# Attention over a graph: the sums of a batch's third and fourth group, moved into the next batch's step

## The chip, the cores and the metric

The kernel runs on one core of a Trainium2 chip. Its time is the device time of one execution in microseconds (us). A core has five engines that run side by side and wait for each other through semaphores: TensorE (PE in the profile: matmuls into PSUM; its weight loads are PEld), VectorE (DVE), ScalarE (ACT), GpSimd (POOL, here the issuer of indirect DMAs) and SyncE (SP, issuer of plain DMAs).

## The reference, cut to what matters

The program is a graph network with two layers. The part at hand is the attention of its first layer, with 8 heads of 32 columns over 6250 nodes and 106250 edges:

```python
h = x @ W_h
s_dst = h @ a_h[:d]
s_src = h @ a_h[d:]
logits = jax.nn.leaky_relu(s_dst[e0] + s_src[e1], NEG_SLOPE)
m = jax.ops.segment_max(logits, e0, num_segments=n)
ex = jnp.exp(logits - m[e0])
denom = jax.ops.segment_sum(ex, e0, num_segments=n) + EPS
alpha = ex / denom[e0]
return jax.ops.segment_sum(alpha[:, None] * h[e1], e0, num_segments=n)
```

For each edge (e0, e1) the row `h[e1]` is fetched, weighted with the exponential of its logit, and summed into node e0.

## The kernel before, in words

The stage is `attend` (L1375). The edges were sorted by their node e0 before it, and stand in 928 tiles of 128 edges. 16 tiles are a batch (`BT`), so there are 58 batches; a pair of tiles belongs to one block of 128 nodes (`BP` = 8 pairs a batch), and four tiles are a group (`TGRP`), so a batch has four groups, counted from 0 in the code and called first to fourth here.

GpSimd (L1420 to L1427) fetches one tile after another with an indirect DMA: 128 rows of 264 floats (256 columns and 8 scores) into one of three buffers `got`. Ahead of each group it waits for `summed`: the sums of the same group three batches ago must be done, since they read that buffer.

The other engines go through steps. `step(q, ahead)` holds the second half of the work on batch q and the first half of that on batch ahead = q + 1. Each engine has its own order, written out by hand; an engine never overtakes its own waiting instruction. In a step:

- VectorE (L1647 on): `members` compares node numbers to make the 0/1 matrices `member` of the batch ahead, four of them (L1563). `running` scans for the running maximum (L1606). `logits` (L1586 to L1601) forms the logits minus the peak, `z`, for batch q. `rescale` (L1576, rows L1582 and L1583) multiplies the sums of the batch's first block by a factor, after a wait for the adds into it. `weigh` (L1568, row L1573) multiplies the fetched rows of one group by their exponentials. `flagged` (L1611 to L1614) and `peaks` (L1620 to L1638) find the maxima of the batch ahead, `ratio` (L1645 to L1649) the exponent of the next factor. `add` (L1551, row L1557) adds one group's two sums from PSUM to the totals of their blocks in SBUF, two adds.
- TensorE (L1474 on): look-ups for batch q (L1486, L1488), transposes for the batch ahead (L1496 to L1508), `total` (L1510, row L1519), which sums a group's rows by node: two sums of two matmuls each, which the profile shows as eight rows, and one product with `wv` for the maxima (L1530).
- ScalarE (L1436 on): the copy of the scores of the batch ahead, which is the instruction that waits for the gather (L1440), the exponentials (L1458, L1459), `floats` (L1434), which turns four matrices `member` into float32 `memberF` for TensorE, and copies.

What ties them around the change: `total` writes alternately to two PSUM buffers `ps_sum`, and its line `wait_past(pe, added, p - 1)` makes the sum with number p wait until VectorE has added the sum with number p - 2. `memberF` has two buffers too, so `floats` of a group waits for the sums two groups back. `weigh` waits for the exponentials, and `rescale` for all adds ahead of it in VectorE's order.

Of the kernel before, what the change touches and what calls it, by code (L numbers as in the profile page):

```python
# [41 lines left out]
BATCHES = TILES[0] // BT  # L42
# [1332 lines left out]
def attend(nc, k):  # L1375
# [5 lines left out]
    with Phase(nc, "attend") as ph:  # L1381
# [29 lines left out]
        GROUPS_IN = BT // TGRP  # L1411
# [5 lines left out]
        with nc.Block() as block:  # L1417
# [12 lines left out]
            def _(act):  # L1430
                def floats(q, j):
                    act.wait_ge(members_ok, q * GROUPS_IN + j + 1)
                    wait_past(act, summed, q * BP + j * 2 - 2)
                    nc.scalar.copy(memberF[j % 2][:, :, :], member[q % 2][:, j * TGRP:j * TGRP + TGRP, :]).then_inc(floats_ok, 1)  # L1434

                def step(q, ahead):  # L1436
# [13 lines left out]
                        wait_past(act, max_ps, ahead)  # L1450
                        nc.scalar.copy(wv[:, :, WIDE - 1], k.last[:, ahead * BT:ahead * BT + BT]).then_inc(flags_ok, 1)
                    if q is not None:
                        for j in range(2):
                            floats(q, j)
                        act.wait_ge(z_ok, q + 1)
                        if ahead is not None:
                            act.wait_ge(run_back, ahead + 1)
                        nc.scalar.activation(ps_exp, z[:, :, :].rearrange("p t h -> p (t h)"), ACT.Exp).then_inc(exp_ok, 1)  # L1458
                        nc.scalar.activation(got[q % 3][:, :, D:ROW], z[:, :, :], ACT.Exp).then_inc(exp_ok, 1)  # L1459
                    if ahead is not None:  # L1460
                        for b in range(2):
                            act.wait_ge(turned, ahead * 2 + b + 1)
                            wait_past(act, looked, ahead)
                            nc.scalar.copy(nodeT[:, b * 8:b * 8 + 8, :].rearrange("p t n -> p (t n)"), ps_n[b][:, :]).then_inc(nodes_ok, 1)
# [10 lines left out]
            def _(pe):  # L1475
                def step(q, ahead):
# [30 lines left out]
                        pe.wait_ge(run_ok, ahead + 1)  # L1507
                        nc.tensor.transpose(ps_score, run[:, :], k.ident[:, :]).then_inc(run_back, 1)  # L1508

                    def total(j):  # L1510
                        if j == 0:
                            pe.wait_ge(exp_ok, 2 * q + 2)
                        pe.wait_ge(weighed, q * GROUPS_IN + j + 1)
                        pe.wait_ge(floats_ok, q * GROUPS_IN + j + 1)
                        for u in range(2):
                            p = q * BP + j * 2 + u
                            wait_past(pe, added, p - 1)
                            for t in range(2):
                                last = nc.tensor.matmul(ps_sum[p % 2][:, 0:ROW], memberF[j % 2][:, u * 2 + t, :],  # L1519
                                                        got[q % 3][:, j * TGRP + u * 2 + t, :], start=(t == 0), stop=(t == 1))  # L1520
                            last.then_inc(summed, 1)

                    if q is not None:
                        total(0)
                    if ahead is not None:
                        pe.wait_ge(wv_ok, ahead + 1)
                        pe.wait_ge(flags_ok, ahead + 1)
# [3 lines left out]
                                                    start=True, stop=True, skip_group_check=True)  # L1531
                        last.then_inc(max_ps, 1)
                    if q is not None:
                        for j in range(1, GROUPS_IN):
                            total(j)

                parts(step)

# [1 line left out]
            def _(dve):  # L1540
# [110 lines left out]
                def step(q, ahead):  # L1651
                    if ahead is not None:
                        for j in range(GROUPS_IN):
                            members(ahead, j)
                    if q is not None and q:
                        add(q - 1, GROUPS_IN - 1)
                    if ahead is not None:
                        running(ahead)
                    if q is not None:
                        logits(q)  # L1660
                        rescale(q)
                        weigh(q, 0)
                    if ahead is not None:
                        flagged(ahead)
                    if q is not None:
# [7 lines left out]
                        add(q, 1)  # L1673
                    if ahead is not None:
                        ratio(ahead)
                    if q is not None:
                        add(q, 2)

                parts(step)
                add(BATCHES - 1, GROUPS_IN - 1)  # L1680


def route(nc, k):
# [995 lines left out]
```

## Time and profile before

| what | us |
|---|---|
| median of 3 runs (lowest, highest) | 6895.43 (6891.4, 6907.19) |
| the profiled execution | 6888.07 |
| its span, first to last instruction | 6886.4 |
| TensorE, VectorE, GpSimd busy over the whole span | 3567.3, 3656.3, 4367.4 |
| the attention stage, from its first gather to its last add | 1531.9 to 2806.6 |

The attention stage is somewhat under a fifth of the span. No engine is busy all the time over the whole span, so the table can't tell what a step waits for. That is read in the stage itself: which engine has no holes in its order there, and which wait ends last.

### The profile page before, as it was taken

What the parts mean: (1) busy time and instruction counts of PE and PEld (TensorE: products, weight loads), DVE (VectorE), ACT (ScalarE), POOL (GpSimd) and SP (SyncE); (2) the same over time, 40 slices, a digit from 0 to 9 for tenths busy, and PEclk for the clock granted to TensorE, in tenths of its full rate; (3) what the DMA queues carried; (4) which work ended last, traced back from release to release, by engine and by line L of the source; (5) the groups of instructions that cost most, each with busy time, mean ns of one, the idle gap of its engine ahead of it and who ended that gap; (6) DMA issues with size and microseconds to landing.
All of it is one profiled execution on the core that took longest, in us unless ns stands there. A gap on an engine that the chain in (4) does not pass through costs nothing. (4 is left out here: it accounts for less than half of the span.)

```text
span 6886.4 us, 74725 instructions
## 1 busy us (share of the span) xinstructions
PE 3567.3 (52%) x17399; PEld 2532.3 (37%) x17399; DVE 3656.3 (53%) x9705; ACT 838.9 (12%) x2337; POOL 4367.4 (63%) x4425
## 2 busy tenths in 40 slices
PE   3355887835666666257980563333332333333365
PEld 1123643224444444145650343333332333333233
DVE  8998558997888888720118542222223222222701
ACT  0000320002222222121110320000000000000110
POOL 0476777767777777567764237777775777776122
PEclk9885989557877787558995865555555555555577
DMA  1000110004433336202220001111122111113013
GB/s 48 1 1 7 39 38 3 1 11 107 107 104 102 102 104 93 54 30 77 75 63 28 16 15 26 26 26 26 26 25 29 25 25 26 26 26 24 10 63 91
DMA packets 261520, 296.35 MB, mean 43 GB/s; under 512 B 124714, under 2 KB 194662, under 8 KB 261334
## 3 DMA queue, kind: packets, MB, share of 16 engines
q0 software_dynamic: 159136, 209.82, 14.9%
q1 hardware_dynamic: 102198, 84.30, 4.0%
q8 instruction: 86, 1.41, 0.1%
q14 instruction: 100, 0.82, 0.0%
HBM read 243.86 MB, written 49.95 MB: 43 GB/s over the span
## 5 line engine op out<-in xcount | busy, mean ns | idle before, releaser
L1325 POOL DMA_INDIRECT conv_got<-gcn_table,conv_slot x1760 | 1721.8, 978 | 695.4 <-issue 535.5
L509 POOL DMA_INDIRECT sorted<-row,slot x1515 | 1535.8, 1014 | 904.6 <-issue 494.2
L1352 PE MATMUL conv_ps_sum<-conv_got,conv_member 128*128 128x64 f32 x3520 | 864.1, 427 | 1457.0 <-DMA conv_got<-gcn_table,conv_slot 1457.0
L1352 PEld LDWEIGHTS conv_ps_sum<-conv_got,conv_member 128*128 128x128 f32 x3520 | 784.0, 328 | 1537.1 <-issue 1494.9
L1367 DVE TENSOR_TENSOR work<-work,conv_ps_sum 128x64 f32 x1760 | 384.2, 218 | 1654.0 <-PE conv_ps_sum L1352 1527.7
L1426 POOL DMA_INDIRECT attend_got<-hs,other x928 | 902.3, 972 | 330.5 <-issue 262.3
L1519 PE MATMUL attend_ps_sum<-attend_got,attend_memberF 128*128 128x264 f32 x1856 | 629.3, 501 | 432.9 <-DVE attend_got L1573 237.0
L1519 PEld LDWEIGHTS attend_ps_sum<-attend_got,attend_memberF 128*128 128x128 f32 x1856 | 443.2, 250 | 568.2 <-issue 274.5
L1340 ACT COPY conv_slot<-other 128x4 int32 (+1 forms) x440 | 84.2, 193 | 2211.1 <-DMA conv_got<-gcn_table,conv_slot 2133.8
L1344 DVE TENSOR_TENSOR conv_member<-ramp,local 128x512 f32<-128x512 f32 x440 | 311.8, 709 | 0.1
L1573 DVE TENSOR_TENSOR attend_got<-attend_got,attend_ps_scan 128x1024 f32<-128x1024 f32 x232 | 277.1, 1215 | 2.0
L1557 DVE TENSOR_TENSOR work<-work,attend_ps_sum 128x264 f32 x464 | 197.9, 427 | 116.7 <-PE attend_ps_sum L1519 88.7
L501 PE MATMUL rank_ps_slot<-rank_place,ident 125*125 125x512 f32 (+1 forms) x392 | 170.5, 559 | 142.1 <-DVE rank_place L464 141.8
L1944 PE MATMUL experts_ps_y<-experts_w,experts_hT 128*128 128x256 f32 (+1 forms) x1024 | 224.7, 380 | 0.8 <-ACT experts_hT L1958 0.8
L1935 PE MATMUL experts_ps_h<-experts_xT,experts_w 128*128 128x489 f32 x512 | 215.9, 580 | 1.4 <-DVE experts_xT L1968 1.4
L1944 PEld LDWEIGHTS experts_ps_y<-experts_w,experts_hT 128*128 128x128 f32 (+1 forms) x1024 | 188.4, 185 | 33.1 <-ACT experts_hT L1958 1.5
L2510 POOL DMA_INDIRECT finish_got<-chosen_out,source x49 | 48.0, 979 | 238.1 <-PEq L2503 223.5
L360 PE MATMUL l_ps_turn<-ident,l_xn 128*128 128x128 f32 x196 | 41.7, 298 | 293.9 <-DVE l_xn L304 292.9
L458 DVE TENSOR_TENSOR_SCAN rank_upto<-rank_ps_ramp,rank_in_block 125x850 f32<-125x850 f32 x98 | 188.1, 1919 | 0.1
L1968 DVE COPY experts_xT<-experts_ps_x 128x489 f32<-128x489 f32 x32 | 19.9, 663 | 299.7 <-PE experts_ps_x L1926 299.7
L1434 ACT CAST attend_memberF<-attend_member 128x512 f32<-128x512 bf16 x232 | 137.7, 617 | 303.7 <-PE attend_ps_sum L1519 303.7
L1828 POOL DMA_INDIRECT chosen_rows<-work,choose_place x49 | 53.6, 1094 | 184.3 <-DVE choose_place L2485 169.7
(523 smaller groups left out, 6193.2 us busy)
## 6 DMA issues: line engine op xcount, KB each, us to landing
conv_got<-gcn_table,conv_slot POOLq DMA_INDIRECT x1760, 2.4
sorted<-row,slot POOLq DMA_INDIRECT x1515, 2.1
experts_w<-in_L_ffn_w SPq DMA_DIRECT2D x16, 1024.0 KB
attend_got<-hs,other POOLq DMA_INDIRECT x928
X<-in_x SPq DMA_DIRECT2D x2, 6144.0 KB
expert_rows<-route_zero SPq DMA_DIRECT2D x1, 7808.0 KB, 26.3
hs<-l_rows SPq DMA_DIRECT2D x48, 132.0 KB
experts_x<-expert_rows SPq DMA_DIRECT2D x16, 384.0 KB
```

The costliest lines, as they stand in the source:

```text
L458: v.tensor_tensor_scan(w.upto[b % 2][:, :], w.all_ones, w.in_block[b % 3][:, :], 0.0, ALU.mult, ALU.add).then_inc(self.upto_ok, 1)
L509: pool.indirect_dma_start(out=k.graph[n].slots, out_offset=bass.IndirectOffsetOnAxis(ap=k.slot[n][:, c:c + 1], axis=0), in_=k.row[n][:, c: ...
L1325: pool.indirect_dma_start(out=self.got[b][:, j, :], out_offset=None, in_=self.table, in_offset=bass.IndirectOffsetOnAxis(ap=self.slot[b][: ...
L1344: return self.nc.vector.tensor_tensor(self.member[b][:, :, :], self.k.ramp[:, 0:P].unsqueeze(1).to_broadcast([P, TGRP, P]), self.graph.loc ...
L1352: last = self.nc.tensor.matmul(ps_sum[j][:, 0:self.width], self.member[b][:, j, :], self.got[b][:, j, :], start=True, stop=True)
L1367: self.nc.vector.tensor_tensor(into, into, ps_sum[j][:, 0:self.width], ALU.add).then_inc(self.adding, 1)
L1426: pool.indirect_dma_start(out=got[q % 3][:, t, :], out_offset=None, in_=k.hs, in_offset=bass.IndirectOffsetOnAxis(ap=g.other[:, q * BT + t ...
L1519: last = nc.tensor.matmul(ps_sum[p % 2][:, 0:ROW], memberF[j % 2][:, u * 2 + t, :], got[q % 3][:, j * TGRP + u * 2 + t, :], start=(t == 0) ...
L1557: v.tensor_tensor(into, into, ps_sum[p % 2][:, 0:ROW], ALU.add).then_inc(added, 1)
L1573: v.tensor_tensor(rows, rows, by, ALU.mult).then_inc(weighed, 1)
L1935: last = nc.tensor.matmul(ps_h[f % 2][:, 0:width], sw1[s][:, c, f * P:(f + 1) * P], xT[:, c, :], start=(c == 0), stop=(c == DC - 1))
L1944: last = nc.tensor.matmul(ps_y[m % 2][0:n, 0:D], hT[:, f, at:at + n], sw2[s][:, f, :], start=(f == 0), stop=(f == FC - 1))
```

## The change

The third and fourth group of batch q are no longer summed in step q but in step q + 1. On TensorE they stand behind the look-ups and transposes of that step, ahead of the first group of batch q + 1. On VectorE all four adds stand behind the first `weigh` of that step, and `rescale` behind them. On ScalarE the two exponentials now come ahead of the first two `floats`. The last step takes its own third and fourth group at its end. No instruction on the data is added or removed. Line numbers of TensorE behind L1519 grow by 3, those of VectorE by 5.

```diff
--- before.py
+++ after.py
@@ -1450,13 +1450,13 @@
                         wait_past(act, max_ps, ahead)
                         nc.scalar.copy(wv[:, :, WIDE - 1], k.last[:, ahead * BT:ahead * BT + BT]).then_inc(flags_ok, 1)
                     if q is not None:
-                        for j in range(2):
-                            floats(q, j)
                         act.wait_ge(z_ok, q + 1)
                         if ahead is not None:
                             act.wait_ge(run_back, ahead + 1)
                         nc.scalar.activation(ps_exp, z[:, :, :].rearrange("p t h -> p (t h)"), ACT.Exp).then_inc(exp_ok, 1)
                         nc.scalar.activation(got[q % 3][:, :, D:ROW], z[:, :, :], ACT.Exp).then_inc(exp_ok, 1)
+                        for j in range(2):
+                            floats(q, j)
                     if ahead is not None:
                         for b in range(2):
                             act.wait_ge(turned, ahead * 2 + b + 1)
@@ -1507,7 +1507,7 @@
                         pe.wait_ge(run_ok, ahead + 1)
                         nc.tensor.transpose(ps_score, run[:, :], k.ident[:, :]).then_inc(run_back, 1)
 
-                    def total(j):
+                    def total(q, j):
                         if j == 0:
                             pe.wait_ge(exp_ok, 2 * q + 2)
                         pe.wait_ge(weighed, q * GROUPS_IN + j + 1)
@@ -1520,8 +1520,11 @@
                                                         got[q % 3][:, j * TGRP + u * 2 + t, :], start=(t == 0), stop=(t == 1))
                             last.then_inc(summed, 1)
 
+                    if q:
+                        for j in range(2, GROUPS_IN):
+                            total(q - 1, j)
                     if q is not None:
-                        total(0)
+                        total(q, 0)
                     if ahead is not None:
                         pe.wait_ge(wv_ok, ahead + 1)
                         pe.wait_ge(flags_ok, ahead + 1)
@@ -1531,8 +1534,10 @@
                                                     start=True, stop=True, skip_group_check=True)
                         last.then_inc(max_ps, 1)
                     if q is not None:
-                        for j in range(1, GROUPS_IN):
-                            total(j)
+                        total(q, 1)
+                    if q == BATCHES - 1:
+                        for j in range(2, GROUPS_IN):
+                            total(q, j)
 
                 parts(step)
 
@@ -1652,14 +1657,15 @@
                     if ahead is not None:
                         for j in range(GROUPS_IN):
                             members(ahead, j)
-                    if q is not None and q:
-                        add(q - 1, GROUPS_IN - 1)
                     if ahead is not None:
                         running(ahead)
                     if q is not None:
                         logits(q)
+                        weigh(q, 0)
+                        if q:
+                            for j in range(2, GROUPS_IN):
+                                add(q - 1, j)
                         rescale(q)
-                        weigh(q, 0)
                     if ahead is not None:
                         flagged(ahead)
                     if q is not None:
@@ -1673,11 +1679,10 @@
                         add(q, 1)
                     if ahead is not None:
                         ratio(ahead)
-                    if q is not None:
-                        add(q, 2)
 
                 parts(step)
-                add(BATCHES - 1, GROUPS_IN - 1)
+                for j in range(2, GROUPS_IN):
+                    add(BATCHES - 1, j)
 
 
 def route(nc, k):
```

VectorE's order from the row of `z` (L1601) of one step on, before. `work` is the table of totals, L1582 and L1583 are the rescale, L1573 is a weighting, L1611 the start of the flags; an ISA row is a computed address:

```order
L1601 TENSOR_TENSOR attend_z<-attend_y 128x128
L1582 ISA
L1582 TENSOR_TENSOR work<-work,attend_factor 128x256
L1583 ISA
L1583 TENSOR_TENSOR work<-work,attend_factor 128x8
L1573 TENSOR_TENSOR attend_got<-attend_got,attend_ps_scan 128x4x256
L1611 TENSOR_TENSOR attend_runE<-attend_ps_scan,last 128x128
```

The same place after the change (L1606 is `z`, L1578 the weighting, L1562 the adds, L1587 the rescale):

```order
L1606 TENSOR_TENSOR attend_z<-attend_y 128x128
L1578 TENSOR_TENSOR attend_got<-attend_got,attend_ps_scan 128x4x256
L1562 ISA
L1562 TENSOR_TENSOR work<-work,attend_ps_sum 128x264
L1562 ISA
L1562 TENSOR_TENSOR work<-work,attend_ps_sum 128x264
L1562 ISA
L1562 TENSOR_TENSOR work<-work,attend_ps_sum 128x264
L1562 ISA
L1562 TENSOR_TENSOR work<-work,attend_ps_sum 128x264
L1587 ISA
L1587 TENSOR_TENSOR work<-work,attend_factor 128x256
```

Behind the first weighting four adds follow each other, with nothing between them but addresses. The rescale comes after them. At the end of a step VectorE's order was, before:

```order
L1649 TENSOR_TENSOR attend_two<-attend_two 128x8
L1557 ISA
L1557 TENSOR_TENSOR work<-work,attend_ps_sum 128x264
L1557 ISA
L1557 TENSOR_TENSOR work<-work,attend_ps_sum 128x264
L1563 TENSOR_TENSOR attend_member<-ramp_b,local 128x512 x4
L1557 ISA
L1557 TENSOR_TENSOR work<-work,attend_ps_sum 128x264
L1557 ISA
L1557 TENSOR_TENSOR work<-work,attend_ps_sum 128x264
L1606 SCALAR_TENSOR_TENSOR attend_run<-attend_freshF,attend_ps_scan 128x128
```

The first row is the end of the ratio; the adds around the four comparisons (L1563), ahead of the scan (L1606), are the ones that have moved.

TensorE's order from the transpose of the scores (L1496) on, before; a sum of 128x264 is one matmul, four of them a group:

```order
L1496 MATMUL attend_ps_scan<-ident,attend_scores 128x128
L1497 MATMUL attend_ps_scan<-fresh,spread 128x128
L1503 MATMUL attend_ps_n<-ident_b,attend_member 128x128 x16
L1508 MATMUL attend_ps_scan<-ident,attend_run 128x128
L1519 MATMUL attend_ps_sum<-attend_got,attend_memberF 128x264 x4
L1530 MATMUL attend_ps_max<-attend_wv,attend_member 128x17 x16
L1519 MATMUL attend_ps_sum<-attend_got,attend_memberF 128x264 x12
```

And after:

```order
L1496 MATMUL attend_ps_scan<-ident,attend_scores 128x128
L1497 MATMUL attend_ps_scan<-fresh,spread 128x128
L1503 MATMUL attend_ps_n<-ident_b,attend_member 128x128 x16
L1508 MATMUL attend_ps_scan<-ident,attend_run 128x128
L1519 MATMUL attend_ps_sum<-attend_got,attend_memberF 128x264 x12
L1533 MATMUL attend_ps_max<-attend_wv,attend_member 128x17 x16
L1519 MATMUL attend_ps_sum<-attend_got,attend_memberF 128x264 x4
```

Eight matmuls of the previous batch now stand behind the transpose of the running maxima (L1508), ahead of the four of the first group; behind the product for the maxima only four are left, and the next step's look-ups (from L1478) follow them.

## Rows read from the trace of the kernel before

**Rows 1.** Busy time by stretch, early in the stage: stretch, length, busy time (rows), clock, DMA share, GB/s

```profile
1600.00:1700.00 100.00, 65.08 (x462) 50.39 (x463) 84.90 (x239) 25.99 (x62) 76.23 (x79) 0.80 0.41 107
```

**Rows 2.** Timeline of VectorE, `z` of batches 1 and 52: start, us, engine, line

```profile
1598.68 0.29 DVE L1601 TENSOR_TENSOR attend_z<-attend_y 128x128 f32<-128x128 f32 x1
...
2680.58 0.29 DVE L1601 TENSOR_TENSOR attend_z<-attend_y 128x128 f32<-128x128 f32 x1
```

**Rows 3.** Timeline of VectorE, one step from `z` to `z`

```profile
2383.85 0.29 DVE L1601 TENSOR_TENSOR attend_z<-attend_y 128x128 f32<-128x128 f32 x1
2384.06 0.42 DVE L1582 TENSOR_TENSOR work<-work,attend_factor 128x256 f32 x1
...
2384.59 1.22 DVE L1573 TENSOR_TENSOR attend_got<-attend_got,attend_ps_scan 128x1024 f32<-128x1024 f32 x1
...
2386.53 2.35 DVE L1573 TENSOR_TENSOR attend_got<-attend_got,attend_ps_scan 128x1024 f32<-128x1024 f32 x2
2388.79 0.42 DVE L1557 TENSOR_TENSOR work<-work,attend_ps_sum 128x264 f32 x1
2389.92 0.43 DVE L1557 TENSOR_TENSOR work<-work,attend_ps_sum 128x264 f32 x1 [0.71 <-PE attend_ps_sum L1519]
2390.27 0.28 DVE L1620 COPY attend_tile_max<-attend_ps_max 128x128 f32<-128x128 f32 x1
...
2394.83 0.42 DVE L1557 TENSOR_TENSOR work<-work,attend_ps_sum 128x264 f32 x1
2395.47 0.43 DVE L1557 TENSOR_TENSOR work<-work,attend_ps_sum 128x264 f32 x1 [0.21 <-DVE work L1557]
...
2397.96 2.49 DVE L1563 TENSOR_TENSOR attend_member<-ramp_b,local 128x512 bf16<-128x512 bf16 x4
2400.36 0.42 DVE L1557 TENSOR_TENSOR work<-work,attend_ps_sum 128x264 f32 x1
...
2401.34 0.41 DVE L1606 TENSOR_TENSOR_SCAN attend_run<-attend_freshF,attend_ps_scan 128x128 f32<-128x128 f32 x1
...
2404.38 0.29 DVE L1601 TENSOR_TENSOR attend_z<-attend_y 128x128 f32<-128x128 f32 x1
```

**Rows 4.** Timeline of TensorE in the same step

```profile
2385.91 3.86 PE L1519 MATMUL attend_ps_sum<-attend_got,attend_memberF 128*128 128x264 f32 x8 [4.30 <-DVE attend_got L1573]
...
2390.04 2.04 PE L1519 MATMUL attend_ps_sum<-attend_got,attend_memberF 128*128 128x264 f32 x8
2395.40 4.16 PE L1519 MATMUL attend_ps_sum<-attend_got,attend_memberF 128*128 128x264 f32 x16 [3.32 <-DVE work L1557]
...
2401.81 0.33 PE L1508 MATMUL attend_ps_scan<-ident,attend_run 128*128 128x128 f32 x1 [0.35 <-DVE attend_run L1606]
```

**Rows 5.** Timeline of ScalarE in the same step

```profile
2384.18 0.28 ACT L1458 ACTIVATE attend_ps_scan<-attend_z 128x128 f32<-128x128 f32 x1 [2.65 <-DVE attend_z L1601]
...
2392.18 0.62 ACT L1434 CAST attend_memberF<-attend_member 128x512 f32<-128x512 bf16 x1 [1.69 <-PE attend_ps_sum L1519]
...
2397.10 0.28 ACT L1440 COPY attend_scores<-attend_got 128x128 f32<-128x128 f32 x1
```

**Rows 6.** Two stretches of the same step, TensorE's granted clock behind the busy times

```profile
2384.00:2386.00 2.00, 0.09 (x1) 0.12 (x1) 1.97 (x5) 1.82 (x4) 1.60 (x2) 0.50 0.50 133
...
2390.00:2392.00 2.00, 2.00 (x16) 1.47 (x12) 1.83 (x9) 0.49 (x1) 1.65 (x2) 0.98 0.18 38
```

**Rows 7.** Timeline of TensorE in the step from 2126.39: third and fourth group

```profile
2137.94 5.27 PE L1519 MATMUL attend_ps_sum<-attend_got,attend_memberF 128*128 128x264 f32 x16 [2.59 <-DVE work L1557]
```

**Rows 8.** Timeline of ScalarE: the copy of the last batch's scores

```profile
2769.52 0.30 ACT L1440 COPY attend_scores<-attend_got 128x128 f32<-128x128 f32 x1 [8.74 <-DMA attend_got<-hs,other]
```

**Rows 9.** Timeline of VectorE, the stage's end: the last two `z`, the last add

```profile
2773.91 0.29 DVE L1601 TENSOR_TENSOR attend_z<-attend_y 128x128 f32<-128x128 f32 x1
...
2794.16 0.29 DVE L1601 TENSOR_TENSOR attend_z<-attend_y 128x128 f32<-128x128 f32 x1
...
2806.13 0.43 DVE L1557 TENSOR_TENSOR work<-work,attend_ps_sum 128x264 f32 x1 [0.46 <-PE attend_ps_sum L1519]
```

## The prediction

> **What bounds the kernel now.** I read the busy times by stretch first, then the step's start times over the whole attention stage, then the timeline of one step engine by engine, and last the stage's end.
>
> The change touches the attention stage alone, which runs from 1531.9 us to 2806.6 us of the span. It is 58 steps, one for each batch of 16 tiles. In its first hundreds of microseconds GpSimd issues 79 gathers in 100 us [rows 1]; a batch has 16, so GpSimd alone would need 16 x 100 / 79 = 20.25 us a step. The reader is to keep that number for comparison with the steps.
>
> The start of the row that writes `z` (the last of the logits) marks a step. It was at 1598.68 for batch 1 and at 2680.58 for batch 52 [rows 2]: 1081.9 us for 51 steps, or 21.21 us each. So a step is longer than GpSimd needs, by 1 us: it isn't what sets most of them, but it isn't far. In the step that starts at 2383.85 VectorE has hardly a hole: from one `z` to the next, at 2404.38, are 20.53 us, and the longest idle time in it is 0.71 [rows 3]. VectorE's own order is the chain, and TensorE adds to it through the waits of the adds (L1557). TensorE idles 4.30 and 3.32 us in the same step [rows 4]. That step is a good one. In the one that starts at 2126.39 the 16 rows of the third and fourth group take 5.27 us in place of 4.16 [rows 7, 4]; the adds behind them come later, and that is where steps of 21 to 22 us come from.
>
> **The change part by part.** I take offsets from `z` of the good step (2383.85 = 0), and let a step of the new order begin there too.
>
> 1. *Two pairs of adds leave the end of the step.* Groups three and four were added around the comparisons, one pair each. The pair at 2400.36 holds VectorE until 2401.34, 0.98 us [rows 3], and the other is the same two instructions. Together -1.96.
>
> 2. *The first weighting now stands directly behind the logits.* It needs the exponentials of ScalarE, which start at 0.33 and take 0.28 [rows 5]. Before, the rescale ran in that time: it starts at 0.21, and the weighting at 0.74 [rows 3]. Now VectorE waits for the exponentials, to about 0.70. Bounds: 0.61, their end, and 0.80. So -0.04 here, and the rescale, which was free, must be paid: 0.74 - 0.21 = +0.53.
>
> 3. *Four adds now stand between the first weighting and the rescale.* A weighting takes 1.13 (the two from 2386.53 to 2388.79 [rows 3]), so the first add starts at 0.70 + 1.13, about 1.84. Its sums are there: TensorE's transpose of the running maxima starts 2.57 us ahead of the next `z` and takes 0.33 [rows 4], so the third group's eight rows start at -2.24, and finish at -0.2 at full clock (2.04 for eight [rows 4]) or at 1.6 at half clock (3.86). The fourth group's sums aren't there. There are two PSUM buffers, so its first half may start only when the first add has emptied one. TensorE starts 0.57 us behind an add's start (2394.83 to 2395.40 [rows 3, 4]): at 2.41. Four rows take a quarter of 4.16, that is 1.04. From TensorE's start to the first reader of eight rows are 2.14 us (2390.04 to ScalarE's 2392.18 [rows 4, 5]) for rows of 2.04 or so, so a latency of about 0.13 comes on top. VectorE finds the first half at 2.41 + 1.17 = 3.58 (it was ready at 1.84 + 2 x 0.64 = 3.12), and the second half at 4.60. The rescale reads what the last add wrote and waits for it; an add followed by such a wait takes 0.64 (2394.83 to 2395.47), so the rescale starts at 5.24. From 1.84 to 5.24 are +3.40. This is the term on which the forecast rests: 1.96 us of adds leave, 3.40 come back, since they now alternate with TensorE over two buffers with nothing of VectorE's put between them.
>
> 4. *The wait inside the adds of the first group goes.* The first group's sums are on TensorE right behind the fourth's, from 4.5 to 6.6, while VectorE rescales, makes flags and weighs. Its two adds took from 2388.79 to 2390.27, 1.48, with 0.71 idle [rows 3]; now 0.98. So -0.50. That is what the change gains in a good step.
>
> 5. *Look-ups and transposes come earlier on TensorE.* They waited behind groups three and four; now they follow the second group. VectorE didn't wait for them in the good step, and the comparisons ahead of them hide them in the new order too: the copy of the scores starts 1.63 us behind the second group's second add (2395.47 to 2397.10 [rows 3, 5]), and the comparisons take 2.4 (2397.96 to 2400.36). I cost this at nothing. If the cover went, each late microsecond would be one of the step.
>
> 6. *The order on ScalarE.* Exponentials ahead of the two casts: the casts have 3 us until TensorE needs the first one at 4.5. Nothing.
>
> 7. *GpSimd.* Gathers into the third and fourth quarter of a buffer wait for sums that now end at about -0.2 and 4.6 of the next step. The fourth quarter, four gathers of 100 / 79 us, is then issued by 4.6 + 5.1 = 9.7, and the scores of that batch are copied at offset 16.7 (the second group's second add starts at 15.0 by the sums above, plus 1.63). 7 us are left for the landing. Nothing in the steps ruled by VectorE.
>
> The sum for a step with TensorE at full clock behind the weighting: 20.53 - 1.96 - 0.04 + 0.53 + 3.40 - 0.50 = 21.96.
>
> **The clock.** After 4.30 us idle the eight rows take 3.86, and the granted clock is 0.50 there; it is 0.98 by 2390 to 2392, and eight rows take 2.04 [rows 4, 6]. That is the 1.2 and the 2.4 GHz level. In the new order the second group's sums run from 9.4 (0.57 behind the first group's first add, at 5.24 + 0.53 for the rescale, 0.81 for the flags, 2386.53 less 2384.59 and 1.13, and 2.26 for two weightings: 8.8) to 11.5, and from there to the transposes at 17 TensorE has only the look-ups, so I expect the third group's eight rows to run at 1.2 GHz as the first group's do now. That costs nothing (1.6 is still ahead of 1.84), and it puts nearly unbroken work ahead of the fourth group, as 3.86 us of it now stand ahead of the 2.04. So I take the fourth group at full clock. The other end: both its halves at half clock, 1.93 each in place of 1.04, +1.8, a step of 23.7. With a small share of such halves I take 22.0 a step, range 21.6 to 22.6.
>
> The Trainium skill ("TensorE: Matmul & The Clock Gate", section "Why this matters for your kernels") asks for no idle gaps over about 3 us between bursts of matmuls. By that rule alone the new order, whose longest holes I work out as 2.5 and 3.0 us, would never fall to the lower clock. The trace speaks against taking it to the letter: 2.59 us of idle stand ahead of rows that are slow [rows 7]. By the rule the step would be 21.96, by the rows 22.0 or somewhat more, so the sum barely moves.
>
> **The sum.** The 51 steps from batch 1 to 52: 51 x 22.0 = 1122.0 against 1081.9, +40.1. The last three batches are held by their gathers: ScalarE waits 8.74 us for the last one [rows 8]. These steps hide VectorE's longer order, but start later, because the gathers' last two groups get their buffers later; between 0 and the issue of one group (5.1 us), I take 3.0. The last full step: +1.8 (22.0 against 20.25, the last two rows of `z`, 2773.91 and 2794.16 [rows 9]). Behind the last `z` the last add starts at 11.97 now [rows 9]. In the new order the second group's adds start at 10.2 and 10.9 (15.0 less 3.4 for the peaks, which the last step doesn't have, and less the flags), and the four behind them come at TensorE's pace of 0.95 or so each, the last at about 14.7: +2.7. Together 40.1 + 3.0 + 1.8 + 2.7 = +47.6. The profiled execution took 6888.07 us (span 6886.4); it becomes 6935.7. The median of the runs is 6895.43, 7.4 above; I forecast 6895.43 + 47.6 = 6943.
>
> **The rivals.**
>
> *The waits go and the step falls to GpSimd's pace (faster).* For it: TensorE's idle of 3.3 us ahead of groups three and four goes, and the slow steps with it; VectorE's busy time fits. A step would be 20.25 to 20.45, the stage 51 x (21.21 - 20.35) = 44 us shorter, less some 5 for the later start of the last gathers: about 6856. Against it: the four adds need sums that can't exist before the add two places ahead, and the rescale has lost its cover. 9%.
>
> *Even.* The slow steps now lose 0.7 us on average over a good one (21.21 against 20.53). If the fourth group's waits were 0.7 to 0.9 us shorter than I work out (TensorE starting nearer to the end of an add), a step would be 21.1 to 21.3 and the time 6898 to 6908. 7%.
>
> *The half clock stays (slower still).* Both halves of group four at 1.2 GHz in each step: 51 x (23.7 - 21.21) = 127, with the tail 7030. For it: TensorE's work between 11.5 and 17 is thin. Against: the eight slow rows ahead. 4%.
>
> *Gathers come too late.* The sums of group three and four free their buffers up to 8 us later. If landing took over 7 us, ScalarE would wait for it in each step; each microsecond beyond is 51 us in all. Inside the 4% above; a mild form is inside my range.
>
> **How the numbers follow.** Forecast slower by my sum: 80%, time 6943. The spread: 0.3 us a step either way is 15 us, the clock's share another 15, the tail 4. With the even case's upper end and half of the clock case, 6910 to 6978. A run of this kernel can't tell less than about 0.2% (14 us) from no change. Faster 9%, same 7%, slower 84%.
>
> **What would show it.** In the new profile a step of the good kind is 21.9 to 22.0 us between rows of `z`. Ahead of the third and fourth of the four adds VectorE waits 0.6 us or so each for TensorE; ahead of the weighting about 0.5 for ScalarE; the 0.71 ahead of the first group's second add is gone. GpSimd's wait for TensorE grows to 1.5 us a step. TensorE's 4.30 us idle is gone and its idle behind the third group is about 2.5 or less. I'm wrong if steps are under 21.3, if the fourth group's rows run at 1.93 for four (then I'm too low), or if ScalarE's copy of the scores waits for DMA in the middle of the stage.

## The result

The changed kernel takes 6959.43 us in the median of 4 runs (6951.72 to 6973.77), the kernel before 6893.41 (4 runs): ratio 1.0097, 95% interval 1.0073 to 1.0121. It is 66 us slower; 48 were forecast. In a later comparison the ratio was 1.0111 (1.0094 to 1.0127).

Absolute times of the whole program differ between chips and runs by more than the effects here: what lies behind the attention stage took 4076 to 4104 us in the profiles of one group of runs and 4160 to 4180 in another. So below I give the ratio, and beside it two numbers of the profile that the rest of the program doesn't touch: the mean step from `z` of batch 1 to `z` of batch 52, and the start of the stage's last add, called the stage end below. Before they are 21.21 us and 2806.13 [rows 2, 9]; after, on VectorE's timeline:

```profile
1597.91 0.29 DVE L1606 TENSOR_TENSOR attend_z<-attend_y 128x128 f32<-128x128 f32 x1
...
2736.05 0.29 DVE L1606 TENSOR_TENSOR attend_z<-attend_y 128x128 f32<-128x128 f32 x1
...
2834.67 0.29 DVE L1606 TENSOR_TENSOR attend_z<-attend_y 128x128 f32<-128x128 f32 x1
...
2853.58 0.29 DVE L1606 TENSOR_TENSOR attend_z<-attend_y 128x128 f32<-128x128 f32 x1
...
2870.08 0.43 DVE L1562 TENSOR_TENSOR work<-work,attend_ps_sum 128x264 f32 x1 [0.46 <-PE attend_ps_sum L1519]
```

1138.14 us for 51 steps, 22.32 each; the last add starts at 2870.08, 63.95 later than before. The profiled execution took 6973.77, 85.7 over that of before; the 22 us beyond the stage lie in parts that the change doesn't touch. The changed kernel's second profile doesn't have them (stage end 2871.59, execution 6953.32).

A step with TensorE at full clock behind the weighting, VectorE (answers to [rows 3]; L1578 is the weighting, L1562 the adds, L1587 the rescale):

```profile
2466.33 0.29 DVE L1606 TENSOR_TENSOR attend_z<-attend_y 128x128 f32<-128x128 f32 x1
2466.97 1.22 DVE L1578 TENSOR_TENSOR attend_got<-attend_got,attend_ps_scan 128x1024 f32<-128x1024 f32 x1 [0.35 <-ACT attend_ps_scan L1456]
2468.11 0.42 DVE L1562 TENSOR_TENSOR work<-work,attend_ps_sum 128x264 f32 x1
2468.74 0.43 DVE L1562 TENSOR_TENSOR work<-work,attend_ps_sum 128x264 f32 x1 [0.21 <-DVE work L1562]
2469.95 0.43 DVE L1562 TENSOR_TENSOR work<-work,attend_ps_sum 128x264 f32 x1 [0.78 <-PE attend_ps_sum L1519]
2470.84 0.43 DVE L1562 TENSOR_TENSOR work<-work,attend_ps_sum 128x264 f32 x1 [0.46 <-PE attend_ps_sum L1519]
2471.48 0.43 DVE L1587 TENSOR_TENSOR work<-work,attend_factor 128x256 f32 x1 [0.21 <-DVE work L1562]
...
2475.08 0.42 DVE L1562 TENSOR_TENSOR work<-work,attend_ps_sum 128x264 f32 x1
2475.72 0.43 DVE L1562 TENSOR_TENSOR work<-work,attend_ps_sum 128x264 f32 x1 [0.21 <-DVE work L1562]
```

And TensorE in this step (answers to [rows 4]):

```profile
2468.68 3.87 PE L1519 MATMUL attend_ps_sum<-attend_got,attend_memberF 128*128 128x264 f32 x16 [1.76 <-DVE work L1562]
2472.97 0.56 PE L1533 MATMUL attend_ps_max<-attend_wv,attend_member 128*128 128x17 bf16 x16 [0.42 <-DVE attend_wv L1619]
2475.65 3.38 PE L1519 MATMUL attend_ps_sum<-attend_got,attend_memberF 128*128 128x264 f32 x8 [2.12 <-DVE work L1562]
...
2483.74 2.21 PE L1503 MATMUL attend_ps_n<-ident_b,attend_member 128*128 128x128 bf16 x16
```

From `z` (2466.33) the first add starts at 1.78, the third at 3.62 after 0.78 idle, the fourth at 4.51 after 0.46, the rescale at 5.15. Forecast were 1.84, 3.58, 4.60 and 5.24. The first group's adds no longer wait for TensorE: 0.21 in place of 0.71. The next `z` is at 2488.25: 21.92 us.

But not all steps are so. Of the 51, 39 take 21.68 to 22.39 us and 12 take 23.40 to 23.62. One of the 12 starts at 2442.82. VectorE, then TensorE, then its clock in 2 us stretches (the column behind the busy times):

```profile
2442.82 0.29 DVE L1606 TENSOR_TENSOR attend_z<-attend_y 128x128 f32<-128x128 f32 x1
...
2447.16 0.43 DVE L1562 TENSOR_TENSOR work<-work,attend_ps_sum 128x264 f32 x1 [1.50 <-PE attend_ps_sum L1519]
2448.92 0.43 DVE L1562 TENSOR_TENSOR work<-work,attend_ps_sum 128x264 f32 x1 [1.33 <-PE attend_ps_sum L1519]
...
2466.33 0.29 DVE L1606 TENSOR_TENSOR attend_z<-attend_y 128x128 f32<-128x128 f32 x1
```

```profile
2440.53 2.68 PE L1519 MATMUL attend_ps_sum<-attend_got,attend_memberF 128*128 128x264 f32 x8
2445.16 5.49 PE L1519 MATMUL attend_ps_sum<-attend_got,attend_memberF 128*128 128x264 f32 x16 [1.95 <-DVE work L1562]
```

```profile
2443.00:2445.00 2.00, 0.21 (x1) 0.00 (x0) 1.65 (x3) 1.02 (x3) 1.21 (x2) 1.00 0.23 68
2445.00:2447.00 2.00, 1.83 (x5) 1.50 (x6) 0.45 (x2) 0.00 (x0) 1.65 (x2) 0.61 0.41 106
```

The third group's eight rows took 2.68 us here, so they ran partly at full clock. TensorE then sat idle for 1.95 us, and the mean clock fell from 1.00 in one 2 us stretch to 0.61 in the next: sixteen rows (fourth group and first group of the next batch) took 5.49 us, not 3.87. VectorE waits 1.50 and 1.33 us.

The 12 long steps can be told by their third group. In all 12 its rows took 2.51 to 2.74 us and TensorE idled 1.89 to 2.12 behind them; in the other 39 they took 2.16 to 2.46 (idle 2.17 to 2.47) or 2.79 to 3.73 (idle 0.78 to 1.84), and the fourth group ran at full clock. So longer idle times than those of the long steps did no harm: the length of the hole alone doesn't decide.

### The profile page after: what moved, and what is told of

It is laid out like the page before. It is cut to its first block and busy times, and to the rows that moved or that the text cites. A ratio compares the mean times of both kernels' runs of the same rounds, so it can differ in the third digit from the quotient of the medians.

```text
span 6972.1 us, 74667 instructions
## 1 busy us (share of the span) xinstructions
PE 3624.8 (52%) x17399; PEld 2547.5 (37%) x17399; DVE 3675.7 (53%) x9705; ACT 844.2 (12%) x2337; POOL 4380.4 (63%) x4425
## 5 line engine op out<-in xcount | busy, mean ns | idle before, releaser
L1519 PE MATMUL attend_ps_sum<-attend_got,attend_memberF 128*128 128x264 f32 x1856 | 584.6, 475 | 220.0 <-DVE work L1562 215.6
L1519 PEld LDWEIGHTS attend_ps_sum<-attend_got,attend_memberF 128*128 128x128 f32 x1856 | 420.5, 238 | 342.7 <-DVE attend_got L1578 245.9
L1578 DVE TENSOR_TENSOR attend_got<-attend_got,attend_ps_scan 128x1024 f32<-128x1024 f32 x232 | 277.2, 1216 | 20.1 <-ACT attend_ps_scan L1456 20.1
L1562 DVE TENSOR_TENSOR work<-work,attend_ps_sum 128x264 f32 x464 | 198.2, 427 | 131.7 <-PE attend_ps_sum L1519 94.3
```

Of the source, the lines that this page charges most:

```text
L1562: v.tensor_tensor(into, into, ps_sum[p % 2][:, 0:ROW], ALU.add).then_inc(added, 1)
L1578: v.tensor_tensor(rows, rows, by, ALU.mult).then_inc(weighed, 1)
```

## Experiments

All were compared with the kernel before on their own chip. Where nothing else is said, they are edits of the changed kernel.

**ScalarE's order alone** (on the kernel before: the exponentials moved ahead of the first two casts).

> The kernel before with ScalarE's order of the changed one alone: the two exponentials ahead of the first two casts. All theories: no change, within 0.2%, mean step 21.2; the casts are needed only behind the first weighting.

Ratio 0.9990 (0.9981 to 1.0000), mean step 21.16, stage end 2801.86. That is no change beyond 0.2%, as expected.

**The four adds apart, in pairs.**

```diff
                         weigh(q, 0)
                         if q:
-                            for j in range(2, GROUPS_IN):
-                                add(q - 1, j)
+                            add(q - 1, 2)
+                        weigh(q, 1)
+                        if q:
+                            add(q - 1, 3)
                         rescale(q)
...
-                        weigh(q, 1)
```

> The changed kernel, with the four adds on VectorE apart: first weighting, adds of the third group, second weighting, adds of the fourth group, rescale. My theory (the four adds wait for TensorE because the two PSUM buffers let only one pair be ahead): the second weighting, 1.13 us, fills the waits of 0.78 and 0.46, so a step at full clock falls from 21.9 to about 20.9 and one with the fourth group at half clock from 23.5 to about 22.3; median near 6900, that is 55 to 60 below the changed kernel. Rival (the buffers of the gathers come free too late, or ScalarE's new order sets the step): both stay as they are, and the time stays at 6950 to 6960.

Ratio 0.9965 (0.9954 to 0.9976); again, under a second label, 0.9982 (0.9973 to 0.9992). Mean step 20.79 in both, stage end 2791.68 and 2792.17. So this kernel beats the one before, and its stage is 78 us shorter than the changed one's, more than the 55 to 60 expected: its good steps are 20.7 and not 20.9, and only 4 steps are long in place of 12. VectorE, from the first pair to the rescale:

```profile
1845.04 0.29 DVE L1606 TENSOR_TENSOR attend_z<-attend_y 128x128 f32<-128x128 f32 x1
...
1847.80 1.21 DVE L1578 TENSOR_TENSOR attend_got<-attend_got,attend_ps_scan 128x1024 f32<-128x1024 f32 x1
1848.93 0.42 DVE L1562 TENSOR_TENSOR work<-work,attend_ps_sum 128x264 f32 x1
1849.56 0.43 DVE L1562 TENSOR_TENSOR work<-work,attend_ps_sum 128x264 f32 x1 [0.21 <-PE attend_ps_sum L1519]
1850.20 0.43 DVE L1587 TENSOR_TENSOR work<-work,attend_factor 128x256 f32 x1 [0.21 <-DVE work L1562]
```

The second weighting stands where the 0.78 and 0.46 of idle time were, and the rescale starts at 5.16, as in the changed kernel: 1.13 us of work have become free. The steps of 23.5 us are gone; four remain between 22.1 and 22.5, each with the fourth group at the lower clock. The rival, by which step and time would stay as they were, is refuted.

The second label's expectation:

> The kernel with the adds apart in pairs once more, to stand beside the single adds on one chip: stage end at 2790 to 2793, 0.2 to 0.35% under the kernel before.

**The rescale ahead of the first weighting.**

```diff
-                    wait_past(dve, added, q * BP)
+                    wait_past(dve, added, q * BP - 4)
...
+                        rescale(q)
                         weigh(q, 0)
                         if q:
                             for j in range(2, GROUPS_IN):
                                 add(q - 1, j)
-                        rescale(q)
```

This kernel leaves out the rescale's wait for the last four adds of the previous batch, so its totals differ; it serves to measure the cover alone.

> The changed kernel, with the rescale ahead of the first weighting again, and its wait for the adds of the previous batch shortened to those of its first two groups; the factor is then applied ahead of two groups of the batch before, so totals differ. My theory (the rescale lost its cover): it runs in the time of the exponentials again, 0.53 and the wait of 0.21 behind the last add go, a step falls by 0.75 to 0.8, 51 steps give 38 to 41 us: median about 6920. Rival (TensorE's pace behind the weighting sets the step, and the rescale is hidden anyway): the time stays within 10 us of 6959.

Its 33 steps with the fourth group at full clock take 21.19 in the mean, where those 39 of the changed kernel take 21.94: 0.75 less, as worked out. The mean of all 51 fell only by 0.5, to 21.82, since the fourth group was slow in 18 steps (22.60 to 23.37) in place of 12. The stage ends at 2841.26, 29 us ahead of the changed kernel where 38 to 41 were expected. Ratio 1.0061 (1.0044 to 1.0077). The cover is worth 0.75 us a step; the clock takes a third of it back.

**Only the fourth group moved.**

```diff
-                            for j in range(2, GROUPS_IN):
-                                add(q - 1, j)
+                            add(q - 1, 3)
                         rescale(q)
...
                     if ahead is not None:
                         ratio(ahead)
+                    if q is not None:
+                        add(q, 2)
```

(TensorE's sums and the last step move in the same way; those lines are left out here.)

> Half of the change: only the fourth group's sums and adds move into the next step, behind the first weighting; the third group stays in its own step, its adds behind the ratio. My theory: a good step is 20.5 - 0.98 + 1.28 + 0.53 - 0.04 - 0.5 = 20.8 us, since both buffers hold finished sums when the adds come and VectorE waits for nothing there; slow steps come from the third group as before. Median 6895 to 6910. Rival (moving any group costs, since the rescale and the gathers' buffers then come late): about half of the 66 us of the whole change, 6925 to 6930.

Good steps take 20.62 to 20.75 (20.8 expected), but there are only 12 of them; most take 21.9 to 22.5. Mean 21.83, stage end 2837.22, ratio 1.0026 (1.0016 to 1.0036). The ratio is 18 us, a little over my 0 to 15; the stage end is 31 us later than before, which is the rival's number. TensorE in a step of 21.95:

```profile
2190.09 2.06 PE L1519 MATMUL attend_ps_sum<-attend_got,attend_memberF 128*128 128x264 f32 x8 [2.80 <-DVE work L1561]
...
2195.32 3.53 PE L1519 MATMUL attend_ps_sum<-attend_got,attend_memberF 128*128 128x264 f32 x8 [2.12 <-DVE work L1561]
2200.78 2.86 PE L1519 MATMUL attend_ps_sum<-attend_got,attend_memberF 128*128 128x264 f32 x8 [1.92 <-DVE work L1561]
```

The sums of the first group now come after 2.80 us idle at full clock, and the second and third group's after it are slow (3.53 and 2.86 in place of 2.04). Over all steps it is the third group that tells them apart: in 14 steps its rows took 2.02 us and the step 20.62 to 21.02; in the other 37 they took 2.76 to 3.86 and the step 21.50 to 23.07. In the kernel before, the rows of the third and fourth group were slow in 29 steps. So I had the mechanism of the adds right and missed that the move changes which rows are slow, and how often; the rival's number came by the clock, not by late buffers or the rescale, which the good steps hold too.

**The look-ups four times over.** The loop over the look-ups (L1484) runs over `list(range(BT)) * 4`.

> The changed kernel, with TensorE's look-ups done four times over (same operands, same place), 2.4 us more of work in the stretch in which it has little else. My theory (the steps of 23.5 us are those in which the fourth group's rows run at 1.2 GHz, because TensorE did little in the stretch before): the clock stays up or returns sooner, the 13 or so long steps go, median about 6938 (13 x 1.6 = 21 less). Rival (the long steps have another cause, such as a late gather): no gain, or a loss if the longer look-ups delay the transposes: 6960 to 6980.

Mean step 22.28, stage end 2866.64, ratio 1.0080 (1.0063 to 1.0096): next to nothing gained. My expectation was half wrong. The clock did come back sooner, in about half of the steps: in 27 of 51 the third group's rows took 1.95 to 1.97 us, full clock, where in the changed kernel they never took less than 2.16. But that did not keep it up. TensorE, in the step from 2112.85:

```profile
2110.44 1.95 PE L1519 MATMUL attend_ps_sum<-attend_got,attend_memberF 128*128 128x264 f32 x8
2115.19 5.49 PE L1519 MATMUL attend_ps_sum<-attend_got,attend_memberF 128*128 128x264 f32 x16 [2.80 <-DVE work L1562]
```

The third group was done sooner, the hole behind it grew to 2.80 us, and the fourth group was slow. So it went in 18 of those 27 steps. In all, 20 steps had a slow fourth group in place of 12, most of them somewhat shorter (22.4 to 23.6): more long steps, each shorter, and the mean stayed. The next expectation still says that the fourfold look-ups left the rows behind them at half clock. I had read that in the steps about 2180, where the transposes took 1.91 at half clock; over all steps it doesn't hold.

**Dense work in the same place.**

```diff
+                        for _ in range(44):
+                            nc.tensor.matmul(ps_max[:, 272:400], k.ident_b[:, :], k.ramp_b[:, 0:P],
+                                             start=True, stop=True, skip_group_check=True)
```

> The changed kernel with 44 dense matmuls (128 columns each, into unused columns of PSUM) ahead of the look-ups of each step, in the stretch that holds little work; they take about 2.5 us at full clock and end before the transposes. The fourfold look-ups, 24 columns each, left the rows behind them at half clock and the mean step at 22.3. If half clock at the fourth group makes the long steps, and thin matmuls don't count as work for the clock, dense ones keep it up: the transposes take 1.1 us again, the 12 steps of 23.5 us go, mean step 21.9 to 22.0, stage 15 to 20 us shorter than the changed kernel's. Rival (the clock at the fourth group doesn't hang on this stretch): mean step still 22.3.

The clock did come back, and it got worse: mean step 23.15, 31 steps over 22.8, stage end 2909.47, ratio 1.019 (1.0137 to 1.0243). TensorE:

```profile
2201.75 4.50 PE L1485 MATMUL attend_ps_max<-ramp_b,ident_b 128*128 128x128 bf16 x44 [1.62 <-issue]
...
2207.09 1.06 PE L1506 MATMUL attend_ps_n<-ident_b,attend_member 128*128 128x128 bf16 x16
...
2208.30 1.95 PE L1522 MATMUL attend_ps_sum<-attend_got,attend_memberF 128*128 128x264 f32 x8
2213.05 3.24 PE L1522 MATMUL attend_ps_sum<-attend_got,attend_memberF 128*128 128x264 f32 x7 [2.79 <-DVE work L1565]
```

The transposes take 1.06 and the third group 1.95, both at full clock. So TensorE is done sooner, idles 2.79 us ahead of the fourth group, and that one is slow. So it was in 40 of the 51 steps; in 10 the same hole of 2.79 us left the clock up. From the 22nd step on, 26 steps in a row take 23.80 to 24.19 us. A small part of that is the added work itself: the 44 matmuls took 4.50 us here, not 2.5, the look-ups and transposes came late, and VectorE waited 0.44 us ahead of its scan, which it doesn't in the changed kernel. This refutes my picture that a clock kept up ahead of the step is enough.

**Dense work behind the third group.** The same matmul, 8 times, between `total(q - 1, 2)` and `total(q - 1, 3)`.

> The changed kernel with 8 dense matmuls (128 columns, into unused columns of PSUM) between the third group's sums and the fourth's, where TensorE waits for the first add. In its trace all 12 steps of 23.4 us and more, of 51, have 1.89 to 2.12 us idle there, behind a third group that ran partly at full clock (2.5 to 2.7 us for eight rows), and the others have mostly less. If the idle time itself drops the clock for the fourth group, the 8 matmuls (0.45 to 0.9 us) cut it to about 1.4 and nearly all long steps go: mean step 21.9 to 22.0, stage end about 2852. Rival (the hole ahead of it doesn't matter, only the stretch before the transposes): mean still 22.3. A third outcome: with the third group wholly at half clock they end behind the first add and delay the fourth group, at most 0.2 us a step.

No step over 22.30, mean 21.91, stage end 2849.98, ratio 1.0071 (1.0054 to 1.0088). TensorE:

```profile
2362.45 2.66 PE L1519 MATMUL attend_ps_sum<-attend_got,attend_memberF 128*128 128x264 f32 x8
2364.95 0.61 PE L1526 MATMUL attend_ps_max<-ramp_b,ident_b 128*128 128x128 bf16 x8
2367.08 3.87 PE L1519 MATMUL attend_ps_sum<-attend_got,attend_memberF 128*128 128x264 f32 x16 [1.52 <-DVE work L1565]
```

The third group's 2.66 us are the case that was always slow in the changed kernel (2.51 to 2.74, 12 of 12 steps). Here 9 steps have it, and in all of them, as in the other 42, the fourth group ran at full clock. The hole is 1.52 us behind the added work, in place of 1.95 to 1.97. 0.6 us of useless work a step take 20 us off the stage, which is the size of the long steps (12 x 1.6 = 19). So the long steps come from the hole between a third group of that length and the fourth, and a little work in it takes them away. Whether the shorter idle time or the work does it isn't shown: two steps still have 1.96 and 2.01 us idle right ahead of the fourth group, and are fast.

**GpSimd held back** (on the kernel before).

```diff
-                            pool.wait_ge(summed, (q - 3) * BP + t // 2 + 2)
+                            pool.wait_ge(summed, (q - 3) * BP + t // 2 + 2 if t < 8 else (q - 2) * BP + t // 4 - 1)
```

> The kernel before, in which GpSimd holds the gathers of a batch's third and fourth group until the next step's first group is half or wholly summed, which is as late as the changed kernel frees these buffers, or later; nothing else is changed. My theory (late buffers cost nothing in the steps that VectorE rules, and something between 0 and 5 us at the stage's end, where the gathers themselves are slow): the first 12 steps, held by GpSimd, may lose a little, the stage ends 3 to 8 us later, time +0 to +0.15%. Rival (late buffers are a large part of the change's loss): the copy of the scores waits for DMA in the middle of the stage, +20 to +40 us.

The copy of the scores did wait in the middle of the stage (waiter, releaser, total us, times, longest; from 1600 to 2740):

```profile
ACT attend_scores L1440 <- DMA attend_got<-hs,other: 162.3, 53, 9.1
```

Most of these waits end ahead of what VectorE needs: the mean step grew by 0.13 to 21.34 and the stage end by 13.9 to 2819.98, more than the 3 to 8 expected and less than the rival's 20. But the ratio, 1.0058 (1.0041 to 1.0074), is 40 us, four times my 0.15% and at the upper end of the rival's range; the stage in the profile has only 14 of them. The profiled execution was the fastest of the four, 6897.48 against 6912.62 to 6923.95; where the rest comes from stays open, so this run doesn't refute the rival. In the changed kernel this copy waits only at both ends of the stage, so the edit holds the gathers longer than the change does. Better evidence is the kernel with the adds apart: it frees the same buffers as late as the changed kernel, and is faster than the kernel before.

**The changed kernel once more.**

> The changed kernel itself, as a companion on this chip for the other kernels of this call: about 0.9 to 1.0% over the kernel before, mean step 22.3, last add of the stage at about 2870 us.

1.0111 (1.0094 to 1.0127), mean step 22.32, stage end 2871.59, again 12 steps over 23.4.

**The adds apart, singly.** `add` gets a third argument that picks one of a group's two adds.

```diff
+                        if q:
+                            add(q - 1, 2, (0,))
                         weigh(q, 0)
                         if q:
-                            for j in range(2, GROUPS_IN):
-                                add(q - 1, j)
-                        rescale(q)
+                            add(q - 1, 2, (1,))
+                        weigh(q, 1)
+                        if q:
+                            add(q - 1, 3, (0,))
                     if ahead is not None:
                         flagged(ahead)
                     if q is not None:
-                        weigh(q, 1)
-                        weigh(q, 2)
+                        if q:
+                            add(q - 1, 3, (1,))
+                        weigh(q, 2)
+                        rescale(q)
                         add(q, 0)
```

> Both groups moved as in the change, but the four adds stand singly between other work on VectorE: add, first weighting, add, second weighting, add, flags, add, third weighting, rescale, then the first group's adds. My theory: the first add runs in the time of the exponentials, no add waits for TensorE even at half clock, VectorE's chain falls to about 19.6 us and GpSimd's gathers set the step: 20.3 to 20.5 us in nearly all steps, stage end near 2775, median 0.45 to 0.6% under the kernel before. Rival (a step can't get under 20.5 to 20.8 for another reason, as with the adds spread in pairs): like that one, 0.35% under.

Ratio 0.9971 (0.9958 to 0.9983), and as a second label, beside the pairs on one chip, 0.9957 (0.9940 to 0.9974). Mean step 20.53 and 20.51, stage end 2776.76 and 2775.61. The stage end is as expected; the first ratio, 0.29% under, is short of my 0.45 to 0.6% and fits the rival's 0.35%, and the steps spread from 19.4 to 21.6. VectorE waits for TensorE for 1.7 us in all from 1600 to 2740, and for 54.7 us ahead of its scan, on a chain that starts with the gathers. GpSimd itself waits only 24.1 us for freed buffers, so the gathers are the limit (second label):

```profile
ACT attend_scores L1440 <- DMA attend_got<-hs,other: 100.1, 53, 8.9
...
DVE attend_run L1611 <- ACT attend_freshF L1443: 54.7, 52, 8.0
...
POOL attend_got L1426 <- PE attend_ps_sum L1519: 24.1, 41, 6.8
...
DVE work L1562 <- PE attend_ps_sum L1519: 1.7, 9, 0.2
```

The second label's expectation:

> The kernel with the adds apart singly once more: stage end at 2775 to 2779, 0.3 to 0.5% under the kernel before, and 10 to 15 us under the pairs.

The stage ends 16.6 us ahead of the pairs' and 30.5 ahead of the kernel before. By stage end and median this is the best version found; the intervals of the two ratios on that chip just touch.

## Why the prediction was right, and where it was off

The direction, the cause and the good step were right. One term, the clock's share in the mean step, was too small. By its own steps:

1. Two pairs of adds leave, the weighting waits for the exponentials (to 0.64; 0.70 forecast), four adds alternate with TensorE over two buffers, the rescale is no longer covered, the 0.71 us wait goes: all five are in the trace at the forecast offsets within 0.1 us, and the 39 steps with TensorE at full clock behind the weighting take 21.94 in the mean (21.96 forecast). The adds in pairs show the alternation, the rescale ahead of the weighting shows the cover.

2. The look-ups and ScalarE's order at nothing: right; ScalarE's order was tested alone, the look-ups' place wasn't.

3. The clock: the term that was too small, and a reason that didn't hold. I took the third group wholly at half clock, 3.86 us, with nearly unbroken work ahead of the fourth. Only 6 of 51 steps were so (3.72 to 3.73). In the others the clock came back within the third group, its rows took 2.16 to 3.32, and TensorE idled 0.8 to 2.5 us ahead of the fourth. That the fourth group still ran at full clock in 39 steps was partly luck. In the 12 with 2.51 to 2.74 us for the third group it fell. So I took 22.0 as the mean and it was 22.32: 51 x 0.32 = 16 us, all that the forecast lacked in the stage (63.95 against 47.6). By the other end of my range, 23.7 for a step with both halves slow, the 12 long steps at 23.54 were sized right; I had their share too small.

The trace disagrees, at the hole of 1.95 us shown above and at those of 2.79 and 2.80 us in the kernels with more work ahead of the transposes, with what the Trainium skill ("TensorE: Matmul & The Clock Gate", section "Why this matters for your kernels") asks for, no idle gaps over about 3 us between bursts: by it none of these rows would be slow.

4. The stage's end, forecast 3.0 + 1.8 + 2.7 = 7.5: from `z` of batch 52 to the last add it is 134.03 against 125.55, +8.5. The sum is near by luck, for by parts I was wrong: +5.3 up to `z` of batch 56, -1.3 for the last full step (18.91; it has no comparisons and no scan, which I had counted), and +4.5 behind the last `z` (16.50 against 11.97; its fourth group was at half clock, with waits of 1.75 and 1.33).

5. GpSimd: no copy of the scores waited for DMA in the middle of the changed stage, as forecast. GpSimd's own waits for freed buffers grew to 2.3 us a step (117.4 us in the 51 steps), more than the 1.5 forecast, and cost nothing there. Holding the gathers back on purpose cost 14 us of stage in the profile, 40 us in the timed runs.

The rival "the step falls to GpSimd's pace" was wrong for this order and nearly right for another: with the same two groups moved and the adds apart singly, a step is 20.5 us (20.25 to 20.45 by the rival) and the stage 30 us shorter (39 by the rival).

## What to carry to other kernels

Work that is moved behind something else should not land in one block on the engine that answers it: with two buffers only one pair can be ready, and the block then runs at the pace of the round trip. Put each piece where its input has been ready for a while, and leave in place what covered another wait. A gap on TensorE of about 2 us can halve the clock for the rows behind it (it did at 1.89 to 2.12 here, and not at 2.17 to 2.47), and making the rows ahead of the gap faster can make the gap, and the step, longer. Read the clock over all steps, not in one or two: in the fourfold look-ups two steps told the opposite of what half of them did.

## What I hadn't expected of the hardware

- With the look-ups done four times, the third group's rows ran wholly at full clock in 27 of 51 steps, and with 44 dense matmuls ahead of them in 50; in the changed kernel in none. Both times more fourth groups were slow: 20 and 40, in place of 12.
- 8 dense matmuls, 0.6 us, between the third and the fourth group left the clock up behind them in all 51 steps.
- With the 44 matmuls, steps settled at 23.9 us each for 26 steps in a row, with the same rows slow each time.
